# Weights of three graph layers laid out in blocks of 128 rows, and the node features read as 128 neighbouring columns

**Trace summary.** One profiled execution on the slowest core, in us unless ns is written; L12 is line 12 of the kernel. 1 busy time (PEld: TensorE's weight loads), 2 busy tenths in 40 slices (PEclk: granted clock), 3 DMA queues, 4 the chain that ended last, 5 costly groups with the idle time before them and its releaser, 6 DMA issues.

```text
span 1988.0 us, 29309 instructions
## 1 busy us (share of the span) xinstructions
PE 1926.9 (97%) x8839; PEld 1563.0 (79%) x8839; DVE 1603.5 (81%) x2129; ACT 588.4 (30%) x687; POOL 733.6 (37%) x328
## 2 busy tenths in 40 slices
PE   3999998899999999999999999999999999999998
PEld 3888886777777777777777777777777777777777
DVE  6955666898888888888888888888888888888886
ACT  3133223422222222222222222222222222222221
POOL 3024344353333333333333333333333333333330
PEclk9999998999999999999999999999999999999999
DMA  4102021122222222222222222222222222222211
GB/s 124 43 22 90 12 68 43 61 88 84 84 84 84 84 84 84 84 84 84 84 84 84 84 84 84 84 84 84 83 81 82 83 84 84 84 82 81 82 62 46
DMA packets 44515, 153.51 MB, mean 77 GB/s; under 512 B 5381, under 2 KB 5506, under 8 KB 43338
## 3 DMA queue, kind: packets, MB, share of 16 engines
q1 hardware_dynamic: 44490, 153.17, 23.4%
HBM read 151.87 MB, written 1.28 MB: 77 GB/s over the span
## 4 chain that ended last, share of the span: by engine, by line
PE 93%; DVE 4%; DMA 1%; issue 1%; ACT 1%; DVEq 0%; SPq 0%; POOL 0%
PE psum L1363 29%; PE psum L1362 29%; PE psum L1364 29%; PE psum L1565 3%; PE psum L1423 2%; DMA h<-x 1%; DVE work L943 1%; PE psum L1384 1%; DVE attn L1261 0%; DVE r_lo L923 0%; DVE bn L948 0%; DVE h L958 0%; DVE r_lo L1050 0%; DVE attn L1249 0%; DVE h L1207 0%
## 5 line engine op out<-in xcount | busy, mean ns | idle before, releaser
L1312 DVE SCALAR_TENSOR_TENSOR h<-psum,attn,h 125x512 f32<-125x512 f32 x819 | 606.0, 747 | 230.6 <-PE psum L1364 219.7
L1362 PE MATMUL psum<-w_hi,r_hi 128*125 128x512 f32 x1626 | 645.6, 397 | 6.7 <-DVE h L1279 4.4
L1363 PE MATMUL psum<-w_hi,r_lo 128*125 128x512 f32 x1626 | 647.2, 398 | 0.0
L1364 PE MATMUL psum<-w_lo,r_hi 128*125 128x512 f32 x1626 | 644.2, 396 | 0.0
L637 POOL TENSOR_TENSOR t_all<-raw 128x1024 f32<-128x1024 f32 x126 | 306.0, 2429 | 791.7 <-DVE unit_lo L923 669.3
L1362 PEld LDWEIGHTS psum<-w_hi,r_hi 128*125 128x125 f32 x1626 | 303.6, 187 | 86.8 <-issue 4.8
L1364 PEld LDWEIGHTS psum<-w_lo,r_hi 128*125 128x125 f32 x1626 | 302.2, 186 | 78.3
L1363 PEld LDWEIGHTS psum<-w_hi,r_lo 128*125 128x125 f32 x1626 | 302.4, 186 | 76.4
L1364 PE MATMUL psum<-unit_lo,r_hi 128*125 128x512 f32 x882 | 346.4, 393 | 0.0
L1362 PE MATMUL psum<-unit_hi,r_hi 128*125 128x512 f32 x882 | 346.2, 393 | 0.0
L1363 PE MATMUL psum<-unit_hi,r_lo 128*125 128x512 f32 x882 | 344.8, 391 | 0.0
(11 more groups left out here) (193 smaller groups left out, 1353.2 us busy)
## 6 DMA issues: line engine op xcount, KB each, us to landing
raw<-L_ffn_value_weight SPq DMA_DIRECT2D x252, 512.0 KB, 3.7
raw<-L_mix_w_qkv SPq DMA_DIRECT2D x3, 1024.0 KB, 16.9
raw<-L_gnn_Wr_t SPq DMA_DIRECT2D x3, 1024.0 KB, 8.4
raw<-L_gnn_Wl_t SPq DMA_DIRECT2D x3, 1024.0 KB, 4.9
raw<-L_ffn_value_weight SPq DMA_DIRECT2D x2, 1024.0 KB, 4.8
h<-x SPq DMA_DIRECT2D x5, 250.0 KB
xm<-x SPq DMA_DIRECT2D x1, 1250.0 KB
out<-xm SPq DMA_DIRECT2D x5, 250.0 KB
```

What stands on the lines that cost most here:

```text
L1312: dve.scalar_tensor_tensor(out=h[:, t, :], in0=bank_at(PAIR_BANK[name])[0:TP, :], scalar=weight(p, kind, t), in1=h[:, t, :], op0=ALU.mult, ...
L1362: pe.matmul(dest, lhs[0], rhs[0], start=start, stop=False, **more)
L1363: pe.matmul(dest, lhs[1], rhs[0], start=False, stop=False, **more)
L1364: return pe.matmul(dest, lhs[0], rhs[1], start=False, stop=stop, **more)
```

**Timings so far.**

- time, median of 3 runs: 1990.67 us (1990.43 to 1991.1)
- the profiled execution's own time: 1989.79 us
- its span in the profile: 1988.0 us
- granted TensorE clock, mean: 0.989 of full speed
- TensorE busy: 1926.9 us, 97% of the span
- VectorE busy: 1603.5 us, 81%
- ScalarE, GpSimd busy: 588.4 us (30%), 733.6 us (37%)
- chain of work that ended last: TensorE 93%, VectorE 4%
- of that chain, line 1565 (aggregation): 3%

**Reference program.**

```python
def _sage_conv(h, src, dst, Wl, bl, Wr):
    msg = h[src]
    s = jax.ops.segment_sum(msg, dst, num_segments=N_NODES)
    cnt = jax.ops.segment_sum(jnp.ones((src.shape[0], 1), h.dtype), dst, num_segments=N_NODES)
    agg = s / jnp.maximum(cnt, 1.0)
    return agg @ Wl.T + bl + h @ Wr.T
...
for Wl, bl, Wr, g, b in params:          # 3 layers
    h = residual + _sage_conv(h, src, dst, Wl, bl, Wr)
    h = _layer_norm(h, g, b)
    h = _prelu(h, a_prelu)
    residual = h
...
x = x + gnn(xn, ...) + mix(xn, ...)
x = x + ffn(layernorm(x), ...)           # 128 experts, sum over attn[n] * (x @ value_weight[n])
```

**Change tried.** The six weight matrices of the graph layers are loaded so that chunk k on partition p holds row 128k + p, where it held row 4p + k. The matmuls and transposes that read h for the graph layers take columns 128k to 128k + 127, where they took every fourth column from k on. The other weights, and the transposes of xm and of the experts' input, keep the order of before.

```diff
+    kb = "(k p) n -> p k n"
...
-        stage_src[stage_r(l)] = stage_r_t.rearrange(kp, k=K)
-        stage_src[stage_l(l)] = stage_l_t.rearrange(kp, k=K)
+        stage_src[stage_r(l)] = stage_r_t.rearrange(kb, k=K)
+        stage_src[stage_l(l)] = stage_l_t.rearrange(kb, k=K)
...
+            def block_cols(k):
+                return slice(128 * k, 128 * k + 128)
...
             def turn_h(i):
-                transposes(("hT", 0, i), lambda k: h[:, i, k::K])
+                transposes(("hT", 0, i), lambda k: h[:, i, block_cols(k)])
...
-                                    pe.matmul(sum_bank(n)[:, c * width:(c + 1) * width], h_r[0][:, j, m::K],
+                                    pe.matmul(sum_bank(n)[:, c * width:(c + 1) * width], h_r[0][:, j, block_cols(m)],
                                               adj[1][:, j, at], start=False, stop=False, skip_group_check=True)
...
-                            ins = pe.matmul(sum_bank(n)[:, c * width:(c + 1) * width], h_r[part][:, i, m::K],
+                            ins = pe.matmul(sum_bank(n)[:, c * width:(c + 1) * width], h_r[part][:, i, block_cols(m)],
                                             adj[0][:, i, at], start=i == 0 and c == 0 and part == 0,
...
-                        transposes(("hT", l + 1, i), lambda k: h[:, i, k::K])
+                        transposes(("hT", l + 1, i), lambda k: h[:, i, block_cols(k)])
```

**Estimate beforehand.** It took TensorE's weight loads as the limit: 21 us from 15 source tiles, half a microsecond from transposes, a possible half-microsecond wait. It took 20.5 us off and predicted 1970.0 us, range 1967.5 to 1974.5.

**Outcome.** Change in run time: -0.97%.

| | before | after |
|---|---|---|
| time, median | 1990.88 us (1990.43 to 1991.65, 4 runs) | 1971.4 us (1967.24 to 1971.74, 4 runs) |
| ratio to before | | 0.9903, 95% interval 0.9892 to 0.9915 |
| the profiled execution's own time | 1989.79 us | 1971.28 us |
| its span | 1988.0 us | 1969.5 us |

The kernel is 19.5 us faster by the medians. The head of the page after has as many instructions as before, and TensorE is busy for 1907.5 us where it was busy for 1926.9: 19.4 us less.

A forecast was written before the change was run, and what follows sets the result against it.

The forecast's parts named there:

- The pace: Aggregation matmuls on TensorE: without the stride, 378 columns take 0.173 us and 252 take 0.117, as in the k projection.
- The sum: Aggregation: each source tile takes 2.3 us instead of 3.73, 1.4 us less; 15 tiles give 21 us.
- The wait that was priced: Fifth source of layer 1: TensorE, arriving 5.6 us earlier, might wait half a microsecond for the split on ScalarE and GpSimd.
- they are issued a stage ahead and should stay off the path: Graph layers' weight DMAs: though cut into smaller pieces, they are issued early enough to delay nothing.
- The smaller pieces: Weight DMAs become 2 KB pieces instead of 8 KB; in the adverse case slower DMAs delay each layer by a microsecond.
- Experts only shift: The experts, most of the kernel's time, start earlier but are otherwise unchanged.
- The transposes: Transposes of h: perhaps 10 ns gained on each of 60, half a microsecond.
- The way to the other side: VectorE's normalisation ends each layer, nothing gained, slower weight DMAs: 1994 us; chances 0.03 within 0.2%, 0.01 slower.

**Why the prediction was right, and where it missed.**

The main cause: the aggregation's 240 matmuls (16 for each source tile of 125 nodes, five tiles, three layers) were paced by their weight loads, because every fourth fp32 column of h was read; with neighbouring columns the load's record falls from 330 to 189 ns, 64 such matmuls from 14.87 to 9.31 us, and the kernel from 1990.88 to 1971.4 us. With the aggregation alone put back to every fourth column the kernel took 1989.81 us, and with the transposes of h and their weights put back, and the aggregation as changed, 1971.71 us. (Wl and Wr are the two weight matrices of a layer: Wl for the sums over the neighbours, Wr for h itself, the "root product". The split of a weight matrix into a high and a low part is done half on ScalarE, half on GpSimd.)

- The pace. The prediction took it from the projection of the attention's k, in the same kernel, where 378 columns took 0.17 to 0.18 us and 252 about 0.12 us past neighbouring weights. The aggregation now has just these paces, and a source tile's 16 matmuls take 2.35 us against the forecast 2.3.
- The sum. It said 1.4 us for each of 15 source tiles, 21 us. They did shrink by that: layers 0 and 2 became 6.7 and 7.1 us shorter, where 7.0 was forecast. With half a microsecond for the transposes that makes 21.5; the prediction took off 20.5, half a microsecond of the difference for a wait and the rest without a named term. The medians give 19.5. That they come so near is in part luck, as the wait did not come and the loss came from elsewhere.
- The wait that was priced is not the one that came. The prediction gave half a microsecond away to the fifth source tile of layer 1 (the second of the three), whose sum might wait for the split of that tile of h. It did not: its first matmul is recorded at 237.99 us, 0.35 us after the tile's transposes began, and the split had ended at 237.64.
- The step that failed is "they are issued a stage ahead and should stay off the path", of the weights' DMAs. The DMA that loads Wr for layer 2 is not issued early: it stands in its queue behind three row loads that wait for the last h tile of layer 0, so it goes out at 236.7 us. Before, the 12.0 us to its landing hid behind the slow sums. After, they were 11.7 us and did not: the split started 2.2 us late, GpSimd's half of it ran into a step of VectorE's normalisation, and that took 2.33 us where it took 0.72. That is the 1.6 us which layer 1 did not return. With this load issued some 27 us earlier, ahead of the row loads, the step took 0.72 us again and layer 1 lasted 42.9 us instead of 44.5. The smaller pieces, which the prediction had named as the danger, were not it: with the transposes and Wr's large pieces put back this load took 12.5 us and layer 1 lasted 45.3 us. Without the row loads in front they do show: the shortest of the three loads of Wr took 5.3 us, where it took 4.7 before.
- "Experts only shift" is off by 0.9 us. TensorE waits 4.4 us for VectorE ahead of the first experts that are taken in pairs, before as after, and starts them at half its clock (granted 0.50 of full speed, 1.2 GHz). After the change some 13 matmuls run at about 0.43 us until the granted clock is full, before it was eight; five more at 0.2 us too much are the difference. The other kernels have 11 to 14 there, the one with the aggregation of before 11, so the aggregation alone does not set it. Each kernel has one trace, and what sets the number was not tried.
- The transposes. The prediction gave them 10 ns each. In the traces four of them hold TensorE for 0.35 us where they held it for 0.39 to 0.42, 10 to 18 ns each. In the whole time this is within the noise: putting them back alone cost 0.3 us by the medians, with overlapping intervals.
- The way to the other side, VectorE's normalisation as the limit of each layer, has a small truth: the loads of h's transposes waited 2.8 us in all for its last step after the change, and 0.9 us before; with the load of layer 2's Wr moved ahead they waited 0.9 us again, so what was added came from the late split of Wr.

**What to carry to other kernels.**

Compare the start-to-start time of matmuls of different widths: where it does not change with the columns (here 0.233 us for 378 and for 252), suspect the weight load, and look first at the gap between the columns that it reads. A reordering elsewhere can close that gap cheaply: here it is the rows of a weight matrix, in its DMA, and with Wr reordered but the aggregation left as before the kernel took 1989.81 us, as before. When a stage gets shorter, look for the load whose time was hidden behind it, and what stands in front of that load in its queue.

**What the runs showed of the hardware.**

A load of 128 fp32 columns took 189 ns with neighbours, 197 ns with every second column and 330 ns with every fourth (steps of 4, 8 and 16 bytes): the price is not in the gap as such, nor in proportion to the span that is read. The Trainium skill, page "SBUF — State Buffer", section "Door 1", has 16-byte lines that "need ≥2 hits per line"; by that rule two of four fp32 are enough and one of four is not, and these three numbers agree. The same note gives "4 fp32" as how far one can stride for free, which the 330 ns contradict; the measurement decides. Other steps were not tried.

A VectorE step with two inputs in SBUF (line 1208: h and the layer's rows) that started during a GpSimd subtraction took 2.33 us instead of 0.72, and ended half a microsecond after the subtraction. In two other kernels with the same late split (the transposes put back, every second column) it took 3.00 and 2.44 us, and also ended half a microsecond after it. A step with one of its two inputs in PSUM (line 1197) in the middle of the same subtraction took its usual 0.75 us. The Trainium skill, page "SBUF — State Buffer", section "Who interferes with whom", says that a VectorE instruction with two SBUF inputs contends with a GpSimd instruction that reads SBUF; the trace agrees on both steps.

The six executions shown reach the first aggregation at 179.4 to 183.5 us, in an order that does not follow the edits. Three reach it at about 183 us (before, after the change, the transposes put back), and in them the granted clock was 0.83 from 120 to 150 us; three reach it at 179.4 to 180.0 us (the aggregation put back, Wr loaded first, every second column), and in them it was 1.00. The windows (length, busy us of TensorE and its matmuls, granted clock, DMA share, GB/s), first after the change and then with Wr loaded first:

```profile
120.00:150.00 30.00, 30.00 (x165) 0.83 0.00 1
```

```profile
120.00:150.00 30.00, 29.61 (x185) 1.00 0.00 1
```
